# Attention in tile pairs, weights laid out on the host and split a head ahead, and the causal mask added by VectorE

**Profile.** One profiled execution on the slowest core, in us unless ns is written; L12 is line 12 of the kernel. 1 busy time (PEld: TensorE's weight loads), 2 busy tenths in 40 slices (PEclk: granted clock), 3 DMA queues, 4 the chain that ended last, 5 costly groups with the idle time before them and its releaser, 6 DMA issues.

```text
span 1179.7 us, 31438 instructions
## 1 busy us (share of the span) xinstructions
PE 1130.7 (96%) x12104; PEld 839.8 (71%) x12104; DVE 923.1 (78%) x2568; ACT 749.6 (64%) x1068; POOL 607.4 (51%) x327
## 2 busy tenths in 40 slices
PE   6799999999999999999999999999999999999786
PEld 4468777776867768687777777777777867667555
DVE  6578878787877878788787878878787877877786
ACT  3466767666676666667666666667666666666562
POOL 4145755555545545455555554545455554545543
PEclk9899999999999999999999999999999999999989
DMA  5178788787897878787787978789887878868753
GB/s 183 29 125 146 139 146 141 136 142 123 147 137 143 136 141 145 129 141 140 146 140 140 147 138 140 132 142 150 136 144 139 139 130 150 137 119 139 127 100 105
DMA packets 591475, 159.50 MB, mean 135 GB/s; under 512 B 574816, under 2 KB 591328, under 8 KB 591328
## 3 DMA queue, kind: packets, MB, share of 16 engines
q1 hardware_dynamic: 591328, 157.49, 76.3%
HBM read 12.71 MB, written 2.10 MB: 13 GB/s over the span
## 4 chain that ended last, share of the span: by engine, by line
PE 87%; DVE 4%; POOL 3%; ACT 2%; DMA 2%; issue 1%; SPq 0%; ACTq 0%; DVEq 0%; POOLq 0%
PE m_ps L460 13%; PE z_ps L542 10%; PE z_ps L543 9%; PE z_ps L544 9%; PE s_ps L594 9%; PE s_ps L595 9%; PE s_ps L596 9%; PE m_ps L469 7%; PE o_ps L612 2%; PE o_ps L613 2%; PE o_ps L614 2%; POOL p_lo L423 2%; DMA pt_lo<-p_lo 1%; PE s_ps L600 1%; PE m_ps L452 1%
## 5 line engine op out<-in xcount | busy, mean ns | idle before, releaser
L423 POOL TENSOR_TENSOR p_lo<-prob,p_hi 128x1280 f16<-128x1280 f32 (+15 forms) x256 | 573.3, 2254 | 539.3 <-ACT p_hi L720 300.7
L729 ACT ACTIVATE prob<-s_ps,exp_bias,c_score 128x1280 f32<-128x1280 f32 (+15 forms) x256 | 322.7, 1260 | 145.8 <-POOL p_lo L423 123.4
L542 PE MATMUL z_ps<-pt_hi,v_hi 128*128 128x128 f16 x2176 | 389.9, 219 | 16.0 <-DVE z_lo L952 9.8
L544 PE MATMUL z_ps<-pt_hi,v_lo 128*128 128x128 f16 x2176 | 389.9, 219 | 0.0
L543 PE MATMUL z_ps<-pt_lo,v_hi 128*128 128x128 f16 x2176 | 389.9, 219 | 0.0
L720 ACT CAST p_hi<-prob 128x1280 f16<-128x1280 f32 (+15 forms) x256 | 279.9, 1093 | 13.6 <-DMA pt_hi<-p_hi 12.5
L542 PEld LDWEIGHTS z_ps<-pt_hi,v_hi 128*128 128x128 f16 x2176 | 212.9, 98 | 36.2 <-issue 20.1
L594 PE MATMUL s_ps<-k_hi,q_hi 128*128 128x512 f16 (+3 forms) x640 | 223.5, 349 | 4.7 <-ACT prob L729 3.1
L543 PEld LDWEIGHTS z_ps<-pt_lo,v_hi 128*128 128x128 f16 x2176 | 212.8, 98 | 15.4
L595 PE MATMUL s_ps<-k_lo,q_hi 128*128 128x512 f16 (+3 forms) x640 | 223.3, 349 | 0.0
L596 PE MATMUL s_ps<-k_hi,q_lo 128*128 128x512 f16 (+3 forms) x640 | 220.8, 349 | 0.0
(11 more groups left out here) (139 smaller groups left out, 1785.4 us busy)
## 6 DMA issues: line engine op xcount, KB each, us to landing
pt_hi<-p_hi SPq DMA_TRANSPOSE x256, 3.6
pt_lo<-p_lo SPq DMA_TRANSPOSE x256, 3.6
acc<-in_L_attn_x SPq DMA_DIRECT2D x4, 512.0 KB, 5.7
w_raw<-in_L_attn_W_Q SPq DMA_DIRECT2D x16, 128.0 KB, 2.3
w_raw<-in_L_attn_W_K SPq DMA_DIRECT2D x16, 128.0 KB, 2.2
w_raw<-in_L_attn_W_V SPq DMA_DIRECT2D x16, 128.0 KB, 2.2
w_raw<-in_L_attn_W_O SPq DMA_DIRECT2D x16, 128.0 KB, 2.7
f_raw<-in_L_ffn_factors SPq DMA_DIRECT2D x1, 2048.0 KB, 11.8
```

What stands on the lines that cost most here:

```text
L423: nc.gpsimd.tensor_tensor(out=p_lo[:, pp, 0:w], in0=prob[:, pp, 0:w], in1=p_hi[:, pp, 0:w], op=ALU.subtract).then_inc(p_lo_ready, 1)
L542: mm(z_ps[:, 0:P], v_hi[:, hp, b, :], pt_hi[:, pt, b, :], start=(b == 0), stop=False)
L544: last = mm(z_ps[:, 0:P], v_lo[:, hp, b, :], pt_hi[:, pt, b, :], start=False, stop=(b == n - 1))
L729: nc.scalar.activation(prob[:, pp, 0:w], s_ps[:, :, :].rearrange("p b n -> p (b n)")[:, b0 * BANK:b0 * BANK + w], ACT.Exp, bias=exp_bias[: ...
```

**Timings so far.**

| what | before |
|---|---|
| time, median of 3 (lowest to highest) | 1179.95 us (1179.44 to 1180.17) |
| profiled execution: its own time, span | 1181.76 us, 1179.7 us |
| mean granted TensorE clock | 0.993 |
| PE busy, share of the span, instructions | 1130.7 us, 96%, 12104 |
| PEld (weight loads, beside PE) | 839.8 us, 71% |
| VectorE (DVE) | 923.1 us, 78% |
| ScalarE (ACT) | 749.6 us, 64% |
| GpSimd (POOL) | 607.4 us, 51% |
| DMA packets, share of 16 engines of the dynamic queue | 591475, 76.3% |
| chain that ended last, by engine | PE 87%, DVE 4%, POOL 3%, ACT 2%, DMA 2%, issue 1% |
| PE busy in tenths, 40 slices | 6799999999999999999999999999999999999786 |
| VectorE busy in tenths, 40 slices | 6578878787877878788787878787878787877786 |
| DMA busy in tenths, 40 slices | 5178788787897878787787978789887878868753 |

**Computes.**

```python
def attn(x, W_K, W_Q, W_V, W_O):                 # x (1, 2048, 256), W_* (16, 128, 256), W_O (256, 2048)
    k = jnp.einsum('ihd,bpd->biph', W_K, x)
    q = jnp.einsum('ihd,bpd->biph', W_Q, x)
    v = jnp.einsum('ihd,bpd->biph', W_V, x)
    scores = jnp.einsum('biph,biqh->biqp', k, q)
    mask = jnp.tril(jnp.ones((pos, pos)))
    masked = scores * mask - 1e10 * (1.0 - mask)
    attn = softmax(masked / sqrt(d_head), axis=-1)
    z = jnp.einsum('biqp,biph->biqh', attn, v)
    z_flat = jnp.transpose(z, (0, 2, 1, 3)).reshape(b, pos, -1)
    return jnp.einsum('df,bqf->bqd', W_O, z_flat)
def ffn(x, factors, bias):                       # factors (8, 256, 256)
    return jnp.einsum('btd,rde->bte', x, factors) / sqrt(8) + bias
x = x + attn(layernorm(x), ...)
x = x + ffn(layernorm(x), ...)
```

**Change tried.** Query tiles go in pairs, two wide ones or two narrow ones, two slots apart. The transposed probabilities of a pair lie side by side, and each block of values is multiplied with 256 columns (128 for the last block, which only the upper tile of the pair needs). z of both tiles fills 256 columns of one PSUM bank, VectorE makes both halves of z for a pair in one instruction each, and the two output products fill one bank. Values of a wide pair are made 6, 7 and 8 slots after its first tile, those of a narrow pair 9 slots after slot 4q, outputs at 9 and 10. Buffers for four tiles of transposed probabilities become buffers for four pairs. The host hands in the weights transposed and laid out, one DMA a head, loaded four heads ahead in the steady part; ScalarE scales and rounds them and GpSimd makes the low halves, two heads ahead, and the transposes on TensorE are gone. The scales of a head are also found two heads ahead. The mask is added by VectorE in place in PSUM, on the 128 columns of the diagonal, before the row maximum, and the mask product on TensorE is gone. The factors are loaded one by one. The core of the diff:

```diff

...
+    WIDE = [(9, 8), (15, 14), (13, 12), (11, 10)]
+    NARROW = [(6, 7), (0, 1), (2, 3), (4, 5)]
+    ORDER = [t for a in range(4) for t in (WIDE[a][0], NARROW[a][0], WIDE[a][1], NARROW[a][1])]
+    NG = H * QT
+    GROUPS = NG // 4
+    PV_WIDE, PV_NARROW, OUT_WIDE, OUT_NARROW = (6, 7, 8), 9, 9, 10
...
+    PLAN = {0: ("k", 0), 1: ("q", 0), 2: ("k", 1), 3: ("q", 1), 4: ("max", 0), 5: ("k", 2), 6: ("spread", 0), 7: ("q", 2),
+            9: ("k", 3), 11: ("q", 3), 12: ("v", 0), 13: ("v", 1), 14: ("v", 2), 15: ("v", 3)}
+    AMAX_SLOT, WQKV_SLOT, WO_SLOT, LOAD_SLOT = 3, 8, 10, 13
...
+    def slot_columns(g):
+        t = tile_of(g)
+        n = 3 * (t + 1) * P
+        what = PLAN.get(g % QT, ("", 0))[0]
+        n += {"k": 6 * BANK, "q": 6 * BANK, "v": 6 * BANK}.get(what, 0)
+        return n + (6 * D if (g - OUT_WIDE) % 4 == 0 or (g - OUT_NARROW) % 4 == 0 else 0)
+    def wide_cuts(q):
+        n = blocks(wide_pair(q))
+        base = [slot_columns(4 * q + d) for d in PV_WIDE]
+        cost = lambda a, b: sum(3 * (2 * P if i < n - 1 else P) for i in range(a, b))
+        cuts = [(i, j) for i in range(1, n) for j in range(i, n)]
+        i, j = min(cuts, key=lambda c: max(base[0] + cost(0, c[0]), base[1] + cost(c[0], c[1]), base[2] + cost(c[1], n)))
+        return [(0, i), (i, j), (j, n)]
...
-        w_raw = sb("w_raw", [P, 4, D], F32)
-        w_hi = sb("w_hi", [P, 3, KD, P], F16)
-        w_lo = sb("w_lo", [P, 3, KD, P], F16)
-        wo_hi = sb("wo_hi", [P, 2, D], F16)
-        wo_lo = sb("wo_lo", [P, 2, D], F16)
+        xt = sb("xt", [P, 2, KD, S], F16)
+        w_raw = sb("w_raw", [P, 2, 4, D], F32)
+        w_hi = sb("w_hi", [P, 2, 3, D], F16)
+        w_lo = sb("w_lo", [P, 2, 3, D], F16)
+        wo_hi = sb("wo_hi", [P, 3, D], F16)
+        wo_lo = sb("wo_lo", [P, 3, D], F16)
...
         p_lo = sb("p_lo", [P, 2, S], F16)
-        pt_hi = sb("pt_hi", [P, PT, QT, P], F16)
-        pt_lo = sb("pt_lo", [P, PT, QT, P], F16)
-        z_hi = sb("z_hi", [P, 2, P], F16)
-        z_lo = sb("z_lo", [P, 2, P], F16)
+        ptw_hi = sb("ptw_hi", [P, 2, QT, 2, P], F16)
+        ptw_lo = sb("ptw_lo", [P, 2, QT, 2, P], F16)
+        ptn_hi = sb("ptn_hi", [P, 2, QT // 2, 2, P], F16)
+        ptn_lo = sb("ptn_lo", [P, 2, QT // 2, 2, P], F16)
...
-        ident_b = sb("ident_b", [P, P], BF16)
-        mask_b = sb("mask_b", [P, P], BF16)
+        mask32 = sb("mask32", [P, P], F32)
         ones32 = sb("ones32", [P, P], F32)
...
-                for j, w in enumerate((w_q, w_k, w_v)):
-                    sp.dma_start(w_raw[:, j, :], w[bass.ds(head, 1)].rearrange("i h d -> h (i d)")).then_inc(w_loaded, 16)
-                sp.dma_start(w_raw[:, 3, :].rearrange("p (k h) -> p k h", k=KD),
-                             wo_dram[:, :, bass.ds(head, 1), :].rearrange("p k i h -> p k (i h)")).then_inc(w_loaded, 16)
+                sp.dma_start(w_raw[:, head % 2, :, :], w_all[head]).then_inc(w_loaded[head % 2], 16)
...
+                    sp.wait_ge(wqkv_lo_ready, head_of(g) + 3)
+                    sp.wait_ge(wo_lo_ready, head_of(g) + 3)
+                    load_weights(head_of(g) + 4)
...
+            def wqkv_lo_half(head):
+                pool.wait_ge(wqkv_hi_ready, head + 1)
+                nc.gpsimd.tensor_tensor(out=w_lo[:, head % 2, :, :], in0=w_raw[:, head % 2, 0:3, :], in1=w_hi[:, head % 2, :, :],
+                                        op=ALU.subtract).then_inc(wqkv_lo_ready, 1)
+            def wo_lo_half(head):
+                pool.wait_ge(wo_hi_ready, head + 1)
+                nc.gpsimd.tensor_tensor(out=wo_lo[:, head % 3, :], in0=w_raw[:, head % 2, 3, :], in1=wo_hi[:, head % 3, :],
+                                        op=ALU.subtract).then_inc(wo_lo_ready, 1)
...
-            def values(it, k, part):
...
-                if part == 0:
-                    pe.wait_ge(pt_hi_ready[pt], transposed(it, k))
...
-                    if exists(it, k - 1):
-                        pe.wait_ge(z_hi_ready, tiles(it, k - 1))
-                        pe.wait_ge(z_lo_ready, tiles(it, k - 1))
-                for b in (range(0, n // 2), range(n // 2, n))[part]:
-                    mm(z_ps[:, 0:P], v_hi[:, hp, b, :], pt_hi[:, pt, b, :], start=(b == 0), stop=False)
-                    mm(z_ps[:, 0:P], v_hi[:, hp, b, :], pt_lo[:, pt, b, :], start=False, stop=False)
-                    last = mm(z_ps[:, 0:P], v_lo[:, hp, b, :], pt_hi[:, pt, b, :], start=False, stop=(b == n - 1))
-                if part == 1:
+            make(("k", 2, 0))
+            make(("q", 2, 0))
+            make(("k", 3, 0))
+            make(("q", 3, 0))
...
+                    w = min(BANK, cols - b * BANK)
+                    ks = slice(b * BANK, b * BANK + w)
+                    mm(s_ps[:, b0 + b, 0:w], q_hi[:, hp, tq], k_hi[:, hp, ks], start=True, stop=False)
+                    mm(s_ps[:, b0 + b, 0:w], q_hi[:, hp, tq], k_lo[:, hp, ks], start=False, stop=False)
+                    last = mm(s_ps[:, b0 + b, 0:w], q_lo[:, hp, tq], k_hi[:, hp, ks], start=False, stop=True)
+                    if b == 1 and nb > 2:
+                        last.then_inc(scores_half, 1)
+                last.then_inc(scores_done, 1)
...
+            def values(q, narrow, a, b):
+                pair = (narrow_pair if narrow else wide_pair)(q)
+                hp, buf, n = head_of(4 * q) % 2, q % 2, blocks(pair)
+                hi, lo = (ptn_hi, ptn_lo) if narrow else (ptw_hi, ptw_lo)
+                if a == 0:
+                    for g in (4 * q + narrow, 4 * q + narrow + 2):
+                        pe.wait_ge(pt_hi_ready[g % 8], 16 * (g // 8 + 1))
+                        pe.wait_ge(pt_lo_ready[g % 8], 16 * (g // 8 + 1))
+                    if q % 4 == 0 and not narrow:
+                        pe.wait_ge(piece_hi_done, hi_count(("v", NC - 1, head_of(4 * q))))
+                        pe.wait_ge(piece_lo_done, lo_count(("v", NC - 1, head_of(4 * q))))
+                    if pv_count(q, narrow) > 1:
+                        pe.wait_ge(z_hi_ready, pv_count(q, narrow) - 1)
+                        pe.wait_ge(z_lo_ready, pv_count(q, narrow) - 1)
+                upper = max(pair)
+                top_i = pair.index(upper)
+                for i in range(a, b):
+                    if i < upper:
+                        to, by = z_ps[:, 0:2 * P], lambda m: m[:, buf, i, :, :].rearrange("p i q -> p (i q)")
+                    else:
+                        to, by = z_ps[:, top_i * P:(top_i + 1) * P], lambda m: m[:, buf, i, top_i, :]
+                    mm(to, v_hi[:, hp, i, :], by(hi), start=(i == 0), stop=False)
+                    mm(to, v_hi[:, hp, i, :], by(lo), start=False, stop=False)
+                    last = mm(to, v_lo[:, hp, i, :], by(hi), start=False, stop=(i == n - 1))
+                if b == n:
                     last.then_inc(pv_done, 1)
+            def output(q, narrow):
+                count, h3 = pv_count(q, narrow), head_of(4 * q) % 3
+                pe.wait_ge(z_hi_ready, count)
+                pe.wait_ge(z_lo_ready, count)
+                if count > 1:
+                    pe.wait_ge(acc_added, 2 * (count - 1))
+                if q % 4 == 0 and not narrow:
+                    pe.wait_ge(wo_hi_ready, head_of(4 * q) + 1)
+                    pe.wait_ge(wo_lo_ready, head_of(4 * q) + 1)
+                for i in range(2):
+                    to, zs = o_ps[:, i * D:(i + 1) * D], slice(i * P, (i + 1) * P)
+                    mm(to, z_hi[:, narrow, zs], wo_hi[:, h3, :], start=True, stop=False)
+                    mm(to, z_hi[:, narrow, zs], wo_lo[:, h3, :], start=False, stop=False)
+                    last = mm(to, z_lo[:, narrow, zs], wo_hi[:, h3, :], start=False, stop=True)
+                last.then_inc(out_full, 1)
...
-                        ks = slice(b * BANK, b * BANK + w)
-                        mm(s_ps[:, b0 + b, 0:w], q_hi[:, hp, tq], k_hi[:, hp, ks], start=True, stop=False)
-                        mm(s_ps[:, b0 + b, 0:w], q_hi[:, hp, tq], k_lo[:, hp, ks], start=False, stop=False)
-                        last = mm(s_ps[:, b0 + b, 0:w], q_lo[:, hp, tq], k_hi[:, hp, ks], start=False, stop=(b < nb - 1))
-                        if b == 1 and nb > 2:
-                            last.then_inc(scores_half, 1)
-                    w = cols - (nb - 1) * BANK
-                    mm(s_ps[:, b0 + nb - 1, w - P:w], ident_b[:, :], mask_b[:, :],
-                       start=False, stop=True).then_inc(scores_done, 1)
...
+            def slot(g):
+                if exists(g):
...
+                    scores(g)
...
+                if planned(g):
+                    make(planned(g))
+                q, d = (g - OUT_WIDE) // 4, (g - OUT_WIDE) % 4
+                if q >= 0 and d == 0 and q < GROUPS:
+                    output(q, 0)
+                q, d = (g - OUT_NARROW) // 4, (g - OUT_NARROW) % 4
+                if q >= 0 and d == 0 and q < GROUPS:
+                    output(q, 1)
```

(102 more changed lines are left out.)

771 lines of the change are left out of this document (338 added, 433 removed).

**After the run.** The kernel now needs 1.5% more time.

The changed kernel took 1196.61 us (median of 4, 1196.49 to 1200.71) beside 1180.06 us of the kernel before (1179.44 to 1181.01): ratio 1.0148, 95% interval 1.0125 to 1.0171. It is slower by 16.6 us. The spans of the two profiled executions, 1179.7 and 1194.7 us, are 15.0 us apart, close to that, so the two traces can be set side by side.

What follows compares the result with a forecast made beforehand. The prediction took TensorE's stream in the steady part to bound the kernel. Its sum was 1180 - 33 (removed from the stream) + 7 (given back) = 1154 us, taken as 1153 us, range 1137 to 1171.

Steps and rivals of the forecast that it cites:

- TensorE's stream gets shorter by about 33 us: Mostly steady part: pairing saves about 5 us, dropped mask products 14 us, dropped weight transposes 14 us; about 33 us in all.
- A few stalls appear, 2 to 4 us in all: Widest tiles' slots: p_lo, transpose, next p_lo takes 8.1 to 8.4 us for two slots; TensorE 15 to 17 for four.
- 10 to 20 us more on VectorE: VectorE: 256 mask adds, 72 us, less weight roundings and half the z instructions; 10 to 20 us busier, still below TensorE.
- the strongest way to slower: Every head: widest tiles' loop and VectorE's longer turn make TensorE wait 2.5 us, 40 over 16 heads; 1190 us; slower: 0.09.
- At the start about 1 us: At the start: GpSimd must make the low weights between two chunks of x, giving back about 1 us.
- The tail longer by 3 us: Tail: output lags 9 to 10 slots instead of 5; 50 blocks remain after the last scores, not 34; about 3 us.

**Why the prediction was wrong.**

It forecast 1153 us, faster by 27; the kernel took 1196.6 us, slower by 16.6.

1. **TensorE's stream gets shorter by about 33 us: right in kind, a little too small.** From start to start, the products that the stream is made of sum up to 68.1 us a head before and 65.6 us after, 2.5 us less. Over the 13 heads 2 to 14 that is 33 us, over all sixteen it would be 40.

2. **"A few stalls appear, 2 to 4 us in all": wrong, and this is the step that failed first.** In the changed kernel TensorE stands still for 2.7 us in every steady head, 35 us over 13 heads, and a head takes 68.2 us where it took 68.0. 2.3 of the 2.7 us are two waits, of 1.0 and 1.3 us, in slots 5 and 7. There the next k or q piece needs a PSUM bank from which VectorE must first read a scale piece: the transposed maximum of the weights of the head after next, or its spread over the partitions. VectorE has that reading queued behind the row maximum of tile 15 or 14, and the scores of tiles 0 and 1 give TensorE only 0.2 to 0.3 us of other work before it needs the bank. The forecast compared sums of busy time, VectorE's with TensorE's, and took 10 to 20 us more on VectorE as harmless. VectorE's busy time grew by 32 us (923.1 to 955.5), but what counts is what is queued ahead of the one instruction that frees the bank. With the scale pieces of heads 2 to 15 left out, on top of an early load of head 2's weights, the kernel took 1174.0 us against 1189.0 us with the early load alone, 15 us less. That is less than the waits they had caused: of 2.3 us a head 1.7 came back as waits for other things.

3. **The mask adds and the loop of the widest tiles as the strongest way to slower: its size was right, its cause in part.** It said 2.5 us a head, by VectorE's mask adds and by the loop in which GpSimd makes p_lo, the low half of the probabilities. 2.7 us it was, but in the changed kernel no scores of a steady head wait for an exponential, and without the mask adds the time fell from 1196.6 to 1185.1 us only. The loop is the next floor under the first, and it is another loop than the one forecast (p_lo, its transpose by DMA, the next p_lo): exponential, high half, GpSimd's p_lo and the next exponential in the same buffer. With the scale pieces gone, the exponentials of tiles 15, 14 and 13 follow one another by 8.7 and 8.3 us, each released by p_lo, as they did by 8.8 and 8.4 us before the change, and a head still takes 67.4 us. Shortening two of these subtractions brought 17 us (1174.0 to 1156.6 us), leaving out the mask adds as well another 11 us (1145.3 us), and the head 65.5 us, TensorE's stream. So three things were stacked under TensorE; the forecast had VectorE's mask work and a loop through p_lo, gave them 2 to 4 us, and did not have the scale pieces.

4. **"At the start about 1 us": wrong by 20 us.** By the start of head 2 the changed kernel is 21.7 us late: 2.7 us at the first exponential, 15.3 in head 0, 3.7 in head 1. The largest part is one load. The DMA queue issues head 2's weights in slot 4, behind the transposes of the tile before, and VectorE wants them in slot 3 and stands still for 10.35 us, with all row maxima behind it. TensorE stands still for 9.64 of these us, and the granted clock fell to 0.50 from 75 to 85 us. With that one load moved to slot 0 head 0 took 80.8 us instead of 91.2 and the kernel 1189.0 us instead of 1196.6. The forecast had no term for the first loads of the pipeline that runs ahead. GpSimd's making of the low weights between two chunks of x, which it did name, is one instruction of 1.6 us on the chain, and TensorE waits 6.3 us for the low weights there where it waited 2.2. The first exponential came between 43.5 and 47.3 us in the ten kernels with this prologue, at 41.3 us before, so the start is later by 2 us at least. A second part of the loss is the scale pieces again, as heads 0 and 1 make those of heads 2 and 3: TensorE waits 10.3 us for them there (0.2 us for the scales in the kernel before), and leaving them out beside the early load brought 5.3 us (152.5 to 147.2 us for the two heads). What makes up the rest was not separated by a run.

5. **The tail longer by 3 us: not borne out in the sum.** From the last score product to the end it is 42.6 us after 33.6, 9.0 us longer; but the work that moved there is gone from the last head, which took 59.3 us up to that product after 69.1. Together they take 101.8 us after 102.7. As the last head should have got 2.5 us shorter by its stream, about 1.6 us are left for the tail, by this estimate.

**The main cause of the outcome**, then: what the change takes off TensorE (33 us over heads 2 to 14) is given back as waits of 2.7 us a head, 2.3 of them for scale pieces that VectorE reads too late, so that these heads gain 5.8 us only; and the prologue and the first two heads cost 21.7 us, 10 of them by a load that is issued one slot after it is needed. In the steady heads no single cure is enough, because three limits lie close under one another, the late reading of the scale pieces, VectorE's mask adds and the loop through GpSimd's p_lo of the widest tiles: heads 2 to 14 took 885.9 us, 875.6 without the mask adds alone, 875.4 without the scale pieces (and with the early load, which left these heads at 885.9), 859.7 with a short p_lo as well, and 849.4 us with all three gone. How the 35 us of waits would divide among them in another order was not measured.

**What to carry to other kernels.**

When the engine that bounds a kernel gets less to do, look in each stage for the second one in line, slot by slot: which instruction frees the bank or buffer that comes next, what is queued ahead of it on its engine, whether the signal is sent with the reading or some instructions later (0.57 us here), and how much other work the first engine has until then. Shares of busy time over the span (VectorE 80% and TensorE 92% here) don't show it. In a pipeline that runs several heads ahead, check the first heads by themselves: for each wait, is the thing waited for issued in an earlier slot, in the order of the queue that issues it? And a theory of one cause is best tried by leaving the suspect out, not by moving it: moved ahead of the second half of the row maximum, the same instructions met GpSimd, and the kernel took 39 us more. Leaving out has its own trap: the suspect's work goes with its waits, and the next limit takes over, so the gain is not the suspect's price.

**What the runs showed of the hardware.**

- **A small instruction of VectorE on SBUF can wait until an instruction of GpSimd ends.** With the scale pieces read ahead of the second half of the row maximum, a 128x4 float32 product (0.23 us when alone) took 1.60 us in each steady head, and a 128x4 bitwise and (0.17 us) took 2.08 us; each ended 0.02 to 0.03 us after a GpSimd subtraction of two tensors in SBUF. Beside it, instructions with a PSUM source (0.15 us) and those of one column (exp_bias, 0.21 us) ran on undisturbed. The Trainium skill, Advanced Engine Details and Errata, VectorE Performance Modes, Mode Summary, says that VectorE's second SBUF port is shared with GpSimd and that GpSimd's instructions and VectorE's two-port ones block each other. For the mode 2x-2p it asks for source and destination in SBUF and an outermost size other than 1 that is even in both, or odd and equal. The trace agrees, since four columns together wait and one by one they don't.
- **An instruction with two tensors in SBUF waits as well, even of one column:** c_score, 0.16 us when alone, took 1.69 us inside a p_lo. The Trainium skill, GPSIMD Engine Reference, Specifications, names contention with VectorE instructions that are in a two-port mode or have two SBUF inputs; the trace agrees for both kinds. So writing one column at a time only passed the wait on to the next instruction.
- **A product of 128 columns costs about 2 ns more than its share of one of 256:** 55.7 ns from start to start (24 in 1.34 us) and 109 ns for 256, against 216 ns for 512. That is all that pairing has to give to TensorE here, about 7 us by this estimate (3072 pairs times 2.2 ns).
- **A stall of TensorE was followed by products at half speed.** In the changed kernel's head 0 it stood still from 69.2 to 78.9 us. The granted clock was 1.00 from 65 to 70 us, 0.66 to 75 us, 0.50 to 85 us and 0.97 to 90 us. At 0.50, the level of 1.2 GHz, products of 128 columns started 0.11 us apart, where they start 0.055 us apart at 1.00.
